# The feed-forward residual added inside PSUM, the last statistics by halves, lead slices and shorter low-rank sums

### What is the reference?

```python
def _layernorm(x, axis=-1, eps=1e-05):
    m = jnp.mean(x, axis=axis, keepdims=True)
    v = jnp.var(x, axis=axis, keepdims=True)
    return (x - m) / jnp.sqrt(v + eps)
...
    def _L0_attn_ref(x, wq, wk, wv, wo):
...
        q = _rope(q, pos)
        k = _rope(k, pos)
...
        scores = jnp.einsum('bqhgd,bshd->bhgqs', qg, k) * sm_scale
        allowed = (j <= i) & (j > i - SLIDING_WINDOW)
        scores = jnp.where(allowed[None, None, None], scores, neg)
        attn = jax.nn.softmax(scores, axis=-1)
        out = jnp.einsum('bhgqs,bshd->bqhgd', attn, v).reshape(B, S, N_Q_HEADS * HEAD_DIM)
        return out @ wo

    def _L0_ffn_ref(x, w1, w3, w2, lora_A1, lora_B1, lora_A3, lora_B3, lora_A2, lora_B2):
...
        def _lora_linear(x, w, a, b):
            base = jnp.einsum('bsd,od->bso', x, w)
            low = jnp.einsum('bsr,or->bso', jnp.einsum('bsd,rd->bsr', x, a), b)
            return base + low * SCALING
        h1 = _lora_linear(x, w1, lora_A1, lora_B1)
        h3 = _lora_linear(x, w3, lora_A3, lora_B3)
        g = jax.nn.silu(h1) * h3
        return _lora_linear(g, w2, lora_A2, lora_B2)
...
    x = _layernorm(x + _L0_attn_ref(x, ...), axis=-1)
    x = _layernorm(x + _L0_ffn_ref(x, ...), axis=-1)
    return x
```

### Which lines change?

- `x_cols` now carries, behind the tokens of each of the four slices of 128 inputs, that slice of the first key head's weights. `project_first` multiplies slice by slice as they come, with ones-matmuls (`warm_up`) in between. The key chunk 0 leaves the list of chunks.
- The low-rank sums (`low_rank`, `low_rank2`) take two matmuls instead of three: the fourth section of the stack holds the low part of the weight, and the matmul with the tokens' low part fills only the first 96 rows of the sum.
- Block 1's down sums go by halves of 256 columns to two banks, the second of them the upper bank of `ps_scores`; the `up` tiles turn through three banks instead of four.
- VectorE adds the residual to the open sums in PSUM (`add_residual`), between tile 1 and tile 2 of the down sums, instead of behind the last of them.
- The last statistics read PSUM, block 1's in two halves; the root of the last two norms is made by ScalarE, the Newton step is cut differently, and ScalarE and VectorE each norm one half of block 1. Three stores instead of two.

```diff
 def chunks_of(u):
 
     if u < 0:
-        return [("k", 0), ("v", 0)] + [("q", n) for n in range(LEAD)] + [("k", 1)]
+        return [("v", 0)] + [("q", n) for n in range(LEAD)] + [("k", 1)]
...
-SPLIT_LIMITS = {-1: 8, 0: 2, 1: 2, 2: 2, UNITS - 1: 1}
+SPLIT_LIMITS = {-1: 7, 0: 2, 1: 2, 2: 2, UNITS - 1: 1}
...
+
+        raw_ctx = ExitStack()
+        x_raw = sb(raw_ctx, "x_raw", [P, KD, LED])
+        raw_ctx.close()
...
-        tile_banks = [ps_proj[0][:, :], ps_proj[1][:, :], ps_scores[:, 0:BANK], ps_scores[:, BANK:2 * BANK]]
+        tile_banks = [ps_proj[0][:, :], ps_proj[1][:, :], ps_scores[:, 0:BANK]]
+
+        down_places = [[(ps_out[0][:, :], slice(0, DIM))],
+                       [(ps_out[1][:, 0:HALF], slice(0, HALF)), (ps_scores[:, BANK:BANK + HALF], slice(HALF, DIM))]]
+        halves = [to for to, _ in down_places[1]]
         ps_turn, ps_low, ps_g, ps_low2 = ps_o, ps_pt, ps_pt, ps_o
...
-            sp.dma_start(x_raw[:, 0, :], x_cols[:, 0, :]).then_inc(x_loaded[0], 16)
+            for k in range(KD):
+                sp.dma_start(x_raw[:, k, :], x_cols[k, :, :]).then_inc(x_loaded[k], 16)
             load_w(0)
-            for k in range(1, KD):
-                sp.dma_start(x_raw[:, k, :], x_cols[:, k, :]).then_inc(x_loaded[k], 16)
-            load_w(1)
             sp.dma_start(cos_sin[:, :, :], rope).then_inc(rope_loaded, 16)
-            load_w(2)
-            load_w(3)
-            load_w(4)
+            for c in range(1, RAW_SLOTS):
+                load_w(c)
             sp.dma_start(merging_sb[:, :, :], merging).then_inc(rules_loaded, 16)
             sp.dma_start(outside_sb[:, :, :], outside).then_inc(rules_loaded, 16)
             sp.dma_start(id_sb[:, :], ident).then_inc(ident_loaded, 16)
             sp.dma_start(rows[:, :, :], x_rows).then_inc(rows_loaded, 16)
             for c in range(RAW_SLOTS, len(CHUNKS)):
                 load_w(c)
-            for b in range(BLOCKS):
-                if b < BLOCKS - 1:
-                    sp.wait_ge(normed, BLOCKS + b + 1)
-                else:
-                    sp.wait_ge(last_normed, 1)
-                sp.dma_start(out[:, b, :], rows[:, b, :]).then_inc(stored, 16)
-            sp.wait_ge(stored, 16 * BLOCKS)
+            sp.wait_ge(normed, BLOCKS + 1)
+            sp.dma_start(out[:, 0, :], rows[:, 0, :]).then_inc(stored, 16)
+            sp.wait_ge(half_normed, 1)
+            sp.dma_start(out[:, 1, 0:HALF], rows[:, 1, 0:HALF]).then_inc(stored, 16)
+            sp.wait_ge(normed, CALLS)
+            sp.dma_start(out[:, 1, HALF:DIM], rows[:, 1, HALF:DIM]).then_inc(stored, 16)
+            sp.wait_ge(stored, 16 * 3)
 
...
+
+            def warm_up(times):
+                for _ in range(times):
+                    pe.matmul(ps_scores[:, 0:BANK], ones[:, 0:P], ones[:, :], start=True, stop=True)
...
+            def project_first():
+
+                ps = ps_proj[0][:, 0:SEEN]
+
+                def with_lo(k):
+                    pe.wait_ge(x_split, k + 1)
+                    w_hi_k, w_lo_k = x(k, slice(SEEN, LED))
+                    pe.matmul(ps, w_hi_k, x_lo[:, k, 0:SEEN], start=False, stop=False)
+                    return pe.matmul(ps, w_lo_k, x_hi[:, k, 0:SEEN], start=False, stop=k == KD - 1)
+
+                for k in range(KD):
+                    pe.wait_ge(x_hi_done, k + 1)
+                    pe.matmul(ps, x_hi[:, k, SEEN:LED], x_hi[:, k, 0:SEEN], start=k == 0, stop=False)
+                    if k < KD - 1:
+                        warm_up(LEAD_WARM_UPS[k])
+                    if k:
+                        with_lo(k - 1)
+                with_lo(KD - 1).then_inc(fill_done, 1)
...
+            def stacked_sums(to, a, moving, start, stop):
+
+
+                if start:
+                    pe.matmul(to, a, moving[0], start=True, stop=False)
+                mm = pe.matmul(to[0:WHOLE, :], a[:, 0:WHOLE], moving[1], start=False, stop=False)
+                return mm if start else pe.matmul(to, a, moving[0], start=False, stop=stop)
...
-                mm = three(ps_low2[:, 0:OWN], w(chunk, slice(DIM, DIM + P)), (g_hi[:, s, :], g_lo[:, s, :]), t == 0, t == HT - 1)
+                mm = stacked_sums(ps_low2[:, 0:OWN], w(chunk, slice(DIM, DIM + P))[0], (g_hi[:, s, :], g_lo[:, s, :]), t == 0, t == HT - 1)
...
-            def down(t, b):
+            def down(t, places):
 
                 chunk, s = ("down", t), t % G_SLOTS
                 if t == 0:
-                    pe.wait_ge(rows_added, b + 1)
-                return three(ps_out[b][:, :], (g_hi[:, s, b * P:(b + 1) * P], g_lo[:, s, b * P:(b + 1) * P]), w(chunk, slice(0, DIM)),
-                             t == 0, False)
-
-            def adapt(b):
+                    pe.wait_ge(rows_added, BLOCKS)
+                    pe.wait_ge(exp_done, UNITS)
+                elif t == 2:
+                    pe.wait_ge(residual_added, 3)
+                for b, (to, cols) in places:
+                    mm = three(to, (g_hi[:, s, b * P:(b + 1) * P], g_lo[:, s, b * P:(b + 1) * P]), w(chunk, cols), t == 0, t == 1, t > 1)
+                return mm
+
+            def adapt(b, to, cols):
 
                 pe.wait_ge(low2_split, 1)
                 pe.wait_ge(stack_split, len(STACKED))
-                pe.matmul(ps_out[b][:, :], low2_stack[:, b * P:(b + 1) * P], w_hi[:, split_slot(("lora_b2", 0)), 0:DIM],
-                          start=False, stop=True).then_inc(ffn_done, 1)
-
+                pe.matmul(to, low2_stack[:, b * P:(b + 1) * P], w_hi[:, split_slot(("lora_b2", 0)), cols],
+                          start=False, stop=True, skip_group_check=True).then_inc(ffn_done, 1)
+
+            all_places = [(b, place) for b in range(BLOCKS) for place in down_places[b]]
 
             pe.wait_ge(ones_set, 1)
-            for _ in range(WARM_UPS):
-                pe.matmul(ps_scores[:, 0:BANK], ones[:, 0:P], ones[:, :], start=True, stop=True)
-            for fill in fills_of(-1):
+            warm_up(WARM_UPS)
+            project_first()
+            for fill in fills_of(-1)[1:]:
...
-                    for b in range(BLOCKS):
-                        mm = down(n, b)
-                    mm.then_inc(down_done, 1)
+                    down(n, all_places).then_inc(down_done, 1)
                     if n == 1:
                         turn_g(PAIRED - 1)
             low_rank2(HT - 2)
             low_rank2(HT - 1)
-            for b in range(BLOCKS):
+            for b, (to, cols) in all_places:
                 for t in (HT - 2, HT - 1):
-                    down(t, b)
-                adapt(b)
+                    down(t, [(b, (to, cols))])
...
             def norm_rows(call):
-                act.wait_ge(factors_done, call + 1)
+                act.wait_ge(factors_done, 2 * (call + 1))
                 b = call % BLOCKS
-                act.activation(rows[:, b, :], rows[:, b, :], ACT.Identity, bias=neg_mean[:, call:call + 1],
+                place, full = {2: (rows[:, 0, :], ps_out[0][:, :]), 3: (rows[:, 1, HALF:DIM], halves[1])}.get(call, (rows[:, b, :], rows[:, b, :]))
+                act.activation(place, full, ACT.Identity, bias=neg_mean[:, call:call + 1],
                                scale=rstd[:, call:call + 1]).then_inc(normed, 1)
+
+            def inverse_root(call):
+
+                act.wait_ge(moments_done, call + 1)
+                act.activation(rstd0[:, call:call + 1], moments[:, call, 1:2], ACT.Abs_reciprocal_sqrt, bias=four_eps[:, :], scale=4.0)\
+                    .then_inc(root_done, 1)
 
...
+            act.activation(warm[:, :], four_eps[:, :], ACT.Abs_reciprocal_sqrt)
             act.wait_ge(low2_done, HT)
             act.activation(low2_stack[:, :], ps_low2[:, 0:OWN], ACT.Copy, scale=LORA_SCALE).then_inc(low2_hi_done, 1)
-            norm_rows(BLOCKS)
+            inverse_root(2)
+            norm_rows(2)
+            inverse_root(3)
+            norm_rows(3)
...
+                raw, hi = w_raw[:, r, 0:WIDTH[chunk[0]]], w_hi[:, s, 0:WIDTH[chunk[0]]]
+                if chunk[0] == "lora_a":
+                    raw, hi = (v.rearrange("p (k c) -> p k c", k=KD)[:, :, WHOLE:P] for v in (raw, hi))
+                    low(hi, raw, hi.bitcast(f32), w_split)
+                    return
+                wide = WIDTH[chunk[0]]
+                if chunk[0] == "down":
+                    wide, last = DIM, slice(DIM + WHOLE, DIM + P)
+                    dve.tensor_tensor(hi[:, last], raw[:, last], hi[:, last].bitcast(f32), ALU.subtract)
+                low(w_lo[:, s, 0:wide], raw[:, 0:wide], hi[:, 0:wide].bitcast(f32), w_split)
...
+            def add_rows(b):
+
+                dve.wait_ge(rows_loaded, 16)
+                dve.wait_ge(out_done, len(OUTS_AT) + b + 1)
                 dve.tensor_tensor(rows[:, b, :], ps_out[b][:, :], rows[:, b, :], ALU.add).then_inc(rows_added, 1)
+
+            def add_residual():
+
+                dve.wait_ge(down_done, 2)
+                dve.wait_ge(normed, BLOCKS)
+                for b in range(BLOCKS):
```

(132 more changed lines are left out.)

9 lines of the change are left out of this document (removed).

### What did one profiled run look like?

One profiled execution on the slowest core, in us unless ns is written; L12 is line 12 of the kernel. 1 busy time (PEld: TensorE's weight loads), 2 busy tenths in 40 slices (PEclk: granted clock), 3 DMA queues, 4 the chain that ended last, 5 costly groups with the idle time before them and its releaser, 6 DMA issues.

```text
span 250.9 us, 4303 instructions; the slowest of 8 cores (248.6 to 250.9 us)
## 1 busy us (share of the span) xinstructions
PE 236.1 (94%) x1539; PEld 213.0 (85%) x1539; DVE 192.6 (77%) x275; ACT 151.6 (60%) x327; POOL 127.2 (51%) x121
## 2 busy tenths in 40 slices
PE   6799997989999999999999999999999999999990
PEld 2599986978999989999989989887879999989970
DVE  2468897888989989989899888967676358486754
ACT  3476787387597496576865857546724346567411
POOL 0036999998779849947797759523400000000001
PEclk9999999999999999999999999999999999999996
DMA  5999735134445525664425531356131068969102
GB/s 133 311 330 240 220 110 152 54 97 157 127 143 134 188 84 168 170 167 125 153 94 165 167 94 45 91 168 165 43 99 52 3 161 198 255 201 239 42 0 84
DMA packets 12261, 35.30 MB, mean 141 GB/s; under 512 B 1488, under 2 KB 2128, under 8 KB 12240
## 3 DMA queue, kind: packets, MB, share of 16 engines
q1 hardware_dynamic: 12240, 35.03, 48.9%
HBM read 34.50 MB, written 0.52 MB: 140 GB/s over the span
## 4 chain that ended last, share of the span: by engine, by line
PE 60%; DVE 5%; issue 5%; DMA 4%; POOL 3%; ACT 3%; POOLq 0%; ACTq 0%
PE ps_proj L373 7%; PE ps_proj L371 7%; PE ps_proj L372 7%; PE ps_out L372 6%; PE ps_out L373 6%; PE ps_out L371 6%; PE ps_scores L437 5%; DMA w_raw<-weights 4%; PE ps_o L371 3%; PE ps_o L372 3%; PE ps_o L373 3%; PE ps_pt L447 3%; POOL masked L823 2%; DVE w_lo L854 1%; ACT w_hi L641 1%
## 5 line engine op out<-in xcount | busy, mean ns | idle before, releaser
L854 DVE TENSOR_TENSOR w_lo<-w_raw,w_hi 128x1024 fp32r<-128x1024 f32 (+2 forms) x67 | 88.7, 1338 | 15.0 <-ACT w_hi L641 14.8
L641 ACT ACTIVATE w_hi<-w_raw 128x1024 fp32r<-128x1024 f32 (+2 forms) x74 | 65.9, 916 | 5.7 <-DMA w_raw<-weights 5.0
L797 POOL TENSOR_TENSOR swapped<-swapped,cos_sin 128x512 f32<-128x512 f32 (+1 forms) x24 | 32.0, 1334 | 36.9 <-ACT swapped L662 36.9
L371 PE MATMUL ps_proj<-x_hi,w_hi 128*128 128x256 f32 (+1 forms) x128 | 38.5, 301 | 0.0
L676 ACT ACTIVATE probs<-ps_scores,neg_max 128x128 f32<-128x128 f32 x64 | 22.7, 367 | 25.0 <-DVE neg_max L917 24.9
L373 PE MATMUL ps_proj<-x_hi,w_lo 128*128 128x256 f32 (+1 forms) x128 | 37.0, 289 | 0.0
L372 PE MATMUL ps_proj<-x_lo,w_hi 128*128 128x256 f32 (+1 forms) x128 | 37.0, 289 | 0.0
L831 POOL TENSOR_TENSOR rstd<-var_eps,minus_half 128x1 f32<-128x1 f32 x4 | 2.2, 550 | 66.0 <-DVE var_eps L955 66.0
L823 POOL TENSOR_SCALAR_AFFINE_SELECT masked<-pt_hi 128x512 fp32r<-128x512 f32 x32 | 25.6, 822 | 12.6 <-ACT pt_hi L683 12.6
L813 POOL TENSOR_TENSOR q_rot<-by_cos,swapped 128x512 f32<-128x512 f32 x16 | 30.3, 1895 | 2.2
L823 POOL TENSOR_SCALAR_AFFINE_SELECT masked<-pt_lo 128x512 fp32r<-128x512 f32 x32 | 26.1, 837 | 0.0
(11 more groups left out here) (138 smaller groups left out, 588.3 us busy)
## 6 DMA issues: line engine op xcount, KB each, us to landing
w_raw<-weights SPq DMA_DIRECT2D x47, 512.0 KB, 4.0
w_raw<-weights SPq DMA_DIRECT2D x16, 256.0 KB, 3.4
w_raw<-weights SPq DMA_DIRECT2D x11, 320.0 KB, 5.2
x_raw<-x_cols SPq DMA_DIRECT2D x4, 192.0 KB, 4.9
rows<-x_rows SPq DMA_DIRECT2D x1, 512.0 KB, 11.3
out<-rows SPq DMA_DIRECT2D x2, 256.0 KB, 2.3
cos_sin<-rope SPq DMA_DIRECT2D x1, 384.0 KB, 8.1
outside_sb<-outside SPq DMA_DIRECT2D x1, 256.0 KB, 11.1
```

The costliest lines, as they stand in the source:

```text
L371: pe.matmul(out_, a[0], b[0], start=start, stop=False)
L641: act.activation(w_hi[:, split_slot(chunk), 0:wide], w_raw[:, raw_slot(chunk), 0:wide], ACT.Copy).then_inc(w_hi_done, 1)
L797: pool.tensor_tensor(part, part, table, ALU.mult).then_inc(by_sin_done, 1)
L854: dve.tensor_tensor(out_, full, hi, ALU.subtract).then_inc(done, 1)
```

### How fast was the old version?

| what | us |
| --- | --- |
| median of three runs | 252.69 (252.3 to 269.15) |
| the profiled execution's own time | 252.62 |
| its span, slowest core (others 248.6 to 250.3) | 250.9 |
| TensorE busy | 236.1 (94%) |
| VectorE busy | 192.6 (77%) |
| ScalarE busy | 151.6 (60%) |
| GpSimd busy | 127.2 (51%) |
| TensorE's busy time in 0 to 12.4, 55 to 190, 190 to 226, 226 to 244.2 | 8.32, 134.83, 35.36, 18.15 |
| last matmul ends, last arithmetic ends | 244.16, 248.05 |

### What happened to the run time?

Slower: a run takes 1.2% more time than it did.

The changed kernel takes 255.85 us (median of 4 runs, 253.82 to 256.55), the kernel before 252.8 in the same comparison (252.3 to 269.15; the last belongs to a state of the chip in which one die runs slower: medians here are over all runs, ratios leave such runs out). The ratio is 1.0122, with a 95% interval of 1.009 to 1.0154: about 3 us slower. The profiled execution took 255.5 us, with a span of 253.1 on its slowest core (251.1 to 253.1 over the cores), where it was 250.9 before.

What follows compares the result with a forecast made beforehand. TensorE was taken to bound the kernel from 12 us until its last matmul. The sum was 252.7 + 3.6 (wait) - 1.6 (low-rank sums) - 0.2 (lead) - 0.1 (end) = 254.4 us, range 251.8 to 256.4.

Steps and rivals of the forecast that it cites:

- The wait: Before the down sums of hidden tile 2, TensorE stands until VectorE's three residual additions are done: 3.6 us lost.
- Adds 1 to 2 us: After standing 3.6 us, TensorE may come back at its lower clock, costing 1 to 2 us; not in the sum.
- The low-rank sums: Each low-rank sum drops one of three matmuls: 1.2 us in the down sums, some 0.4 from narrower ones, 1.6 us saved.
- The eight narrow matmuls: Eight dropped low-rank matmuls, narrower than those in the down sums: some 0.4 us saved.
- The wide ones: Dropped 256-column low-rank matmuls in the down sums, ten of eleven counting, spaced 0.12 us: 1.2 us saved.
- The lead: At the start the first fill gains 1 to 2 us, but a later fill's chunk limits the saving to 0.2 us.
- The end: Two additions and two statistics leave the serial chain; root queueing, three stores and table load offset this: 0.1 us saved.
- The way that was named for an end on the other side: Splits ahead of the additions come earlier, so hardly any wait, and the lead's gain survives: 249.8 us; no separate chance given.

### Why was the prediction right in its direction, and where its sum was off?

The forecast was 254.4 us, within 251.8 to 256.4; the kernel took 255.85 us against 252.8 before, a ratio of 1.0122.

**The main cause.** TensorE, which bounds this kernel, stands for 4.35 us before the down sums of hidden tile 2, because VectorE adds the residual to the open sums only after all five weight splits of that step, and it then works 5.6 us at half its clock (granted clock 0.50). With the additions and this wait alone put into the kernel before, it took 258.61 us against 252.06 (ratio 1.0242). With the additions left where the change put them and TensorE kept busy with matmuls of ones while it waits, the ratio fell from 1.0122 to 1.0026: 2.4 us of the loss are the clock. With the additions and their wait left out, the rest of the change ran in 250.34 us (0.9922).

**The wait, forecast as 3.6 us: right in mechanism, 0.75 us too small.** In the kernel before, with only the additions put in, it was 3.3 us. In the changed kernel it was 4.35, because TensorE came to it 2.4 us earlier, while VectorE, whose last split of the step waited 0.94 us for a late chunk, came only 1.6 us earlier. The sum took the gains ahead of the wait as gains of the whole; but a gain on one side of a meeting of two engines only makes the wait longer.

**"Adds 1 to 2 us" for the lower clock, named but left out of the sum: the step that failed.** The forecast said that a TensorE that stood may come back at its lower clock, and counted nothing for it. In the changed kernel the clock fell on every core, and that took 2.5 us on the slowest (5.64 us for sums that took 3.15 before).

**The low-rank sums, forecast as 1.6 us: too small.** The eight narrow matmuls that go were counted as 0.4 us by their columns. Before, 128-column matmuls stood 0.11 us apart, as 256-column ones do, and 1.2 us appeared between the turn of block 0 and the end of the second low-rank sum. Nearly all of it is in the two sums themselves: they took 1.39 and 1.28 us before (186.13 to 187.52, 194.88 to 196.16) and 0.84 and 0.74 after (185.21 to 186.05, 193.35 to 194.09), 1.1 us less. The wide ones gave what was forecast: from up tile 5 to the last matmul seven matmuls are dropped at 0.12 us each, 0.8 us, and the changed kernel caught up 4.44 - 3.46 = 0.98.

**The lead, forecast as 0.2 us: wrong for the reason given, small in effect.** The forecast held the third fill to the chunk that landed at 14.06 us, as the same bytes go ahead of it. It was split from 12.83 us on and the third fill started 1.58 us earlier. In the first 12.4 us the queues moved 237 GB/s, 221 before; which of the loads' order and their longer rows does that was not tried. By the end of the attention 0.86 us was left of it, and with the additions moved early the kernel took no longer with the old lead (251.59 us) than with the new (252.71). What the forecast did not look at is the clock: with the new lead the granted clock was 1.00 in the first 20 us on every core, in the kernel before 0.83 to 1.00, and with the old lead in the changed kernel 0.83 to 0.91.

**The end, forecast as 0.1 us: too small.** The chain from the last matmul to the last arithmetic is 2.83 us, 3.89 before: 1.06 us gained. The forecast rightly saw the second root queue behind a norm of 0.78 us on ScalarE. It did not follow the last statistics (0.42 us on half the columns, where an addition of 0.68 and statistics of 0.69 stood in a row) through the chain. The table load cost what was feared: the low-rank copy waits for it until 244.65, and the adapting matmul starts about 0.1 us late.

So the sum came near by luck: two errors of opposite sign. In the spans the change cost 6.9 us around the additions, where 3.6 were forecast, and gained 6.9 - 2.2 = 4.7 elsewhere, where 1.9 were forecast. The times differ by 0.7 us more than the spans (255.5 and 252.62 us for spans of 253.1 and 250.9). That is no chance of one run: the kernel before, with or without the additions, took 1.7 to 1.8 us beyond the span of its slowest core in all runs compared whose spans are known, and the kernels with the rest of the change took 1.7 to 3.2 (2.1 in the mean for the changed kernel). This is a small cost of the change that the forecast had no term for; where it arises was not looked into. The way that was named for an end on the other side, that the splits ahead of the additions come earlier, did happen by 1.6 us, but TensorE came earlier still, by 2.4.

**What stood behind the wait.** With the additions moved to just behind the first split, the wait for them vanished from the trace, yet the kernel took 252.71 us (ratio 0.9981), not the 249 that the two prices promise. TensorE then waited 0.6 to 3.4 us, by core, for gate splits that VectorE does behind the splits of late weights, and on the core with 3.4 us its clock was 0.53 for 3.6 us soon after. Without the additions these waits were 1.1 us or less. In the changed kernel the wait for the additions had hidden this: on that same core ScalarE waited for no weights between 215 and 228 us, where with the additions moved it waited 2.51 and 1.34 us.

### What carries over to other kernels?

When work moves from the end of a kernel into the middle of another engine's list, look up what stands ahead of it there: the work itself was 1.4 us of TensorE's wait, what stood in front of it 2.9. Where a kernel's time is that of its slowest core, price a wait of some microseconds on TensorE as the wait plus the work behind it at half clock, taken from the trace, and try idle matmuls in it if it can't be removed. And when a wait goes, ask which engine or transfer was next behind: here 3.5 of the 6.8 us came back, and TensorE waited for late weights next.

### What did the runs show of the hardware that was not expected?

- After waits of 3.30 and 4.35 us in the midst of steady work the granted clock was 0.50 in the next 6.0 and 5.6 us of the two rows shown (0.50 to 0.76 in that stretch over the cores of the changed kernel). The length of the wait did not decide it alone: behind waits of 2.10 and 2.59 us on two cores the clock was 0.50, behind waits of 2.89 us and, on two cores, 3.41 us it stayed at 1.00. With the changed kernel's wait filled by 19 matmuls of ones the clock stayed at 1.00.
- 128-column float32r matmuls stood as far apart (0.11 us) as 256-column ones (0.11 to 0.12), so halving a matmul's columns below 256 saved nothing, and dropping one saved as much as a matmul twice as wide. Of the 128-column ones, those whose weight load was 96 columns instead of 128 took 0.08 to 0.09 us. The down sums of 512 columns cut into two of 256 (0.12 us each, 0.23 for the whole) cost nothing.
- The load of ScalarE's table for the root took 1.28 us, and the next activation began 0.02 us behind it (243.24 + 1.28 = 244.52, then 244.54). The Trainium skill, page "ScalarE: Activation LUTs", section "What ACT_TABLE_LOAD costs", has 1283 ns for the load, which this trace confirms, and 1380 ns more for a drain, which it does not show at this place, where ScalarE had just finished; the measured 1.28 us decides.
